# A graph layer with a mixture of experts: layer norm at the end of the feed-forward, unread matmuls in waits, stacked second blocks

**Trace summary.** How to read it: one execution, slowest core, us unless ns; L and a number is a source line. 1 busy time by engine, 2 the same in 40 slices (tenths; PEclk the granted TensorE clock), 3 DMA queues, 4 the chain that set the end, 5 groups by cost and what they waited for, 6 DMA issues and landing times. The chain is left out here.

```text
span 817.9 us, 13330 instructions
## 1 busy us (share of the span) xinstructions
PE 758.2 (93%) x4993; PEld 632.5 (77%) x4993; DVE 547.0 (67%) x937; ACT 461.2 (56%) x748; POOL 221.3 (27%) x156
## 2 busy tenths in 40 slices
PE   3998899999999979799999599979999999999994
PEld 2664688788878865599998499868889888888893
DVE  6637997979797844444222644357888788888855
ACT  5254686868687752733342523227667667676640
POOL 9340786868687750000000001300000000000022
PEclk9999899999999999899999689989999999999997
DMA  8231920000000007000000700956666776767214
GB/s 267 81 49 54 323 56 2 1 2 1 2 1 2 2 2 264 5 1 1 1 1 1 232 1 19 375 191 231 220 222 214 234 242 222 260 225 229 80 56 153
DMA packets 66460, 92.46 MB, mean 113 GB/s; under 512 B 6723, under 2 KB 44197, under 8 KB 65877
## 3 DMA queue, kind: packets, MB, share of 16 engines
q1 hardware_dynamic: 64149, 85.77, 32.1%
q0 software_dynamic: 2240, 5.76, 2.3%
HBM read 80.69 MB, written 10.82 MB: 112 GB/s over the span
## 5 line engine op out<-in xcount | busy, mean ns | idle before, releaser
L682 POOL TENSOR_TENSOR bias_exp_hi<-edge_exp_hi,mask 128x640 fp32r<-128x640 f32 x40 | 98.0, 2450 | 72.6 <-PE ps L828 32.3
L1806 PE MATMUL ps<-xT,w_hi 128*128 128x480 f32 (+7 forms) x512 | 111.1, 339 | 3.7 <-DVE w_lo L1621 3.6
L1806 PEld LDWEIGHTS ps<-xT,w_hi 128*128 128x128 f32 x512 | 83.2, 191 | 10.2 <-issue 3.8
L1621 DVE TENSOR_TENSOR w_lo<-weights_far,w_hi 128x1024 fp32r<-128x1024 f32 x64 | 78.0, 1219 | 3.1 <-ACT w_hi L1721 2.7
L1607 POOL DMA_INDIRECT weights_far<-slot_results,gate x5 | 5.2, 1034 | 272.2 <-DMA slot_results<-weights_near 271.0
L1808 PEld LDWEIGHTS ps<-xT,w_lo 128*128 128x128 f32 x512 | 74.0, 191 | 1.7
L1808 PE MATMUL ps<-xT,w_lo 128*128 128x240 f32 (+7 forms) x512 | 74.9, 269 | 0.0
L828 PE MATMUL ps<-onehot,bias_exp_hi 128*128 128x314 f32 x400 | 69.5, 320 | 5.5 <-POOL bias_exp_hi L682 5.0
L1721 ACT ACTIVATE w_hi<-weights_far 128x1024 fp32r<-128x1024 f32 x64 | 67.2, 1051 | 0.0
L828 PE MATMUL ps<-onehot,bias_exp_lo 128*128 128x314 f32 x400 | 65.3, 310 | 0.0
L828 PEld LDWEIGHTS ps<-onehot,bias_exp_hi 128*128 128x128 f32 x400 | 59.4, 193 | 6.5 <-POOL bias_exp_hi L682 5.2
(11 more groups left out here) (270 smaller groups left out, 1650.8 us busy)
## 6 DMA issues: line engine op xcount, KB each, us to landing
weights_far<-in_L_ffn_w SPq DMA_DIRECT2D x64, 512.0 KB, 5.4
weights_near<-in_L_ffn_w SPq DMA_DIRECT2D x32, 512.0 KB, 3.6
weights_near<-in_L_gnn_W SPq DMA_DIRECT2D x1, 4096.0 KB, 14.4
weights_near<-in_L_gnn_Wqkv SPq DMA_DIRECT2D x3, 1024.0 KB, 7.8
weights_ff<-in_L_gnn_W SPq DMA_DIRECT2D x1, 3072.0 KB, 13.3
weights_lo_shared<-in_L_ffn_sw SPq DMA_DIRECT2D x6, 512.0 KB, 7.7
weights_near<-in_L_ffn_sw SPq DMA_DIRECT2D x6, 512.0 KB, 6.3
slot_rows<-zeros SPq DMA_DIRECT2D x1, 2944.0 KB, 26.4
```

Of the source, the lines that this page charges most:

```text
L682: pool.tensor_tensor(to.rearrange("p t (h d) -> p t h d", h=H), e[:, b, :, :].unsqueeze(3).broadcast_to([P, CT, H, BN]), m.unsqueeze(2).br ...
L1621: dve.tensor_tensor(to[1], raw_rest[n] if v == V else raw[u][n], to[0], ALU.subtract)\
L1806: pe.matmul(both(bank, cap), w[u % 2][0][:, c, cut], xT(r)[:, c, :, :], start=c == 0, stop=False)
```

**Starting point.**

| | before |
|---|---|
| time, median of 3 runs (lowest to highest) | 819.65 us (819.62 to 820.09) |
| time of the profiled execution | 819.31 us |
| its span in the profile | 817.9 us |
| granted TensorE clock, mean | 0.967 of full speed |
| PE busy (TensorE matmuls) | 758.2 us, 93% |
| DVE busy (VectorE) | 547.0 us, 67% |
| ACT busy (ScalarE) | 461.2 us, 56% |
| POOL busy (GpSimd) | 221.3 us, 27% |

**Computes.**

```python
x = x + gnn(layernorm(x))          # attention over edges (8 heads), Wo, then a feed-forward:
    # h2 = layer_norm(h1, ln2_g, ln2_b)
    # h2 = gelu(h2 @ W1 + b1) @ W2 + b2          W1 512x2048, W2 2048x512
    # return h1 + h2
x = x + ffn(layernorm(x))          # 8 experts, each node takes the best 2:
    shared = silu(xt @ sw1) * (xt @ sw3) @ sw2       # 512x1024, 512x1024, 1024x512
    scores = xt @ gate_w.T
    _, idx = top_k(scores + biases, 2)
    p = sigmoid(top_k(scores, 2)[0]); p = p / p.sum(-1)
    h = silu(einsum('td,edh->eth', xt, w1)) * einsum('td,edh->eth', xt, w3)
    y = einsum('eth,ehd->etd', h, w2)
    out = einsum('te,etd->td', comb, y) + shared
```

**Modification.**

- `keep_awake` issues matmuls of 128 x 512 whose result nobody reads. They stand at the end of the projections, at the start and before the last turn of the attention, before the last two turns and before each turn of the second layer norm in the feed-forward, and behind the first turn of the experts.
- The layer norm ahead of the routing, its transposes, the loads of the gate and of the first shared weights, and the first half of the first shared product move from the routing stage into the end of the feed-forward's block, tile by tile. The last two `down` finish tiles 0 to 3 first. The first half of the feed-forward's first product and of the shared expert's first product wait for three tiles instead of five.
- The scores are computed as 8 rows by 2 x 314 nodes, copied by ScalarE and transposed, instead of 40 matmuls of 8 columns.
- In the experts, where a second block has at most 64 rows (experts 3 to 6), the high and low part of the hidden rows lie side by side and are one set of weights: two matmuls per block instead of three; VectorE adds the two halves of the result. `results` stands ahead of `weights_lo(v + 1, 0)`.

```diff
+def stacked(rows):
+
+    return 0 if rows > P // 2 else P // 2 if rows > P // 4 else P // 4
...
+def keep_awake(pe, bank, ident, filler, times):
+
+
+    for _ in range(times):
+        pe.matmul(bank[:, 0:D], ident[:, :], filler[:, 0:D], start=True, stop=True)
...
             back(2)
+            keep_awake(pe, psum[0], ident, iota_n, 3)
...
+            keep_awake(pe, psum[4], ident, iota_n, 3)
...
+            pe.wait_ge(inv_ready, NB - 1)
+            keep_awake(pe, psum[0], ident, iota_n, 3)
             turn(NB - 1)
             weighted_sums(NT - 1)
...
+            sp.wait_ge(split_lo, 2 * MC - 1)
+            for to, frm in ((moe1, sw1[:, 0:UW].rearrange("(c p) n -> p c n", p=P)),
+                            (moe3, sw3[:, 0:UW].rearrange("(c p) n -> p c n", p=P)),
+                            (moe2, sw2[0:UW, :].rearrange("(c p) n -> p c n", p=P))):
+                sp.dma_start(to, frm).then_inc(moe_in, 16)
...
+            def moe_measure(t):
+
                 n = own_rows(t)
                 dve.wait_ge(y_ps, t + 1)
                 dve.tensor_tensor(xs[0:n, t, :], xs[0:n, t, :], psum[t][0:n, :], ALU.add).then_inc(y_sb, 1)
+                dve.wait_ge(y_sb, t + 1)
+                o.link(dve.bn_stats(stats[:, t, :], xs[:, t, :]))
+                dve.bn_aggr(mv[:, t, :], stats[:, t, :]).then_inc(moe_mv, 1)
+
+            def moe_factors(t):
+
+                dve.wait_ge(moe_std, t + 1)
+                o.link(dve.reciprocal(rstd[:, t:t + 1], std[:, t:t + 1]))
+                dve.scalar_tensor_tensor(out=below_mean[:, t:t + 1], in0=mv[:, t, 0:1], scalar=-1.0,
+                                         in1=rstd[:, t:t + 1], op0=ALU.mult, op1=ALU.mult).then_inc(moe_scale, 1)
+
+            def moe_low(t):
+                dve.wait_ge(moe_hi, t + 1)
+                cut = slice(t * P, (t + 1) * P)
+                dve.tensor_tensor(rows_T[1][:, :, cut], psum[t][:, :].rearrange("p (c n) -> p c n", c=DC),
+                                  rows_T[0][:, :, cut], ALU.subtract).then_inc(moe_lo, 1)
+
+            for t in range(NT):
+                moe_measure(t)
+                if t:
+                    moe_factors(t - 1)
+                if t >= 3:
+                    moe_low(t - 3)
+            moe_factors(NT - 1)
+            for t in range(2, NT):
+                moe_low(t)
 
         @block.scalar
         def _(act):
@@ -1037,12 +1120,47 @@
...
+            act.wait_ge(moe_in, 48)
...
+            def moe_row(t):
+                act.wait_ge(moe_scale, t + 1)
+                act.activation(vs[:, t, :], xs[:, t, :], ACT.Identity, bias=below_mean[:, t:t + 1],
+                               scale=rstd[:, t:t + 1]).then_inc(moe_rows, 1)
+
+            def moe_high(t):
+                act.wait_ge(moe_turned, t + 1)
+                if t < NT - 2:
+                    act.activation(hT[:, :, t * P:(t + 1) * P], psum[t][:, :].rearrange("p (c n) -> p c n", c=DC), ACT.Copy)\
+                       .then_inc(moe_moved, 1)
+                act.activation(rows_T[0][:, :, t * P:(t + 1) * P], psum[t][:, :].rearrange("p (c n) -> p c n", c=DC),
+                               ACT.Copy).then_inc(moe_hi, 1)
+
...
             def turn(t):
+                if t >= NT - 2:
+                    pe.wait_ge(columns_ready, 1)
+                    keep_awake(pe, psum[7], ident, iota_n, NT - t)
...
+                    if m == 0:
+                        pe.wait_ge(rows_lo, NT if half else 3)
...
+            down(MC - 2, range(NT - 1))
+            down(MC - 1, range(NT - 1))
+            down(MC - 2, range(NT - 1, NT))
+            down(MC - 1, range(NT - 1, NT))
+            pe.wait_ge(u_sb, 2 * MC)
+            for t in range(NT):
+                keep_awake(pe, psum[7], ident, iota_n, 1)
+                pe.wait_ge(moe_rows, t + 1)
+                for c in range(DC):
+                    last = pe.transpose(psum[t][:, c * P:(c + 1) * P], vs[:, t, c * P:(c + 1) * P], ident[:, :])
+                last.then_inc(moe_turned, 1)
+            keep_awake(pe, psum[7], ident, iota_n, 2)
+            pe.wait_ge(moe_lo, 3)
+            for n in range(2):
+                pe.wait_ge(moe_split_lo, n + 1)
+                for i, (wp, xp) in enumerate(passes):
+                    for c in range(DC):
+                        last = pe.matmul(up_bank[n][:, 0:SH], w1s[n][wp][:, c, :], rows_T[xp][:, c, 0:SH],
+                                         start=i == 0 and c == 0, stop=i == 2 and c == DC - 1)
+                last.then_inc(moe_a_ps, 1)
...
+            up(0, range(1, 2))
+            pe.wait_ge(moved, NT)
+            for half in range(2):
                 for c in range(DC):
-                    last = pe.matmul(score_ps[:, t * EX:(t + 1) * EX], hT[:, c, t * P:(t + 1) * P], gate_t[:, c, :],
+                    last = pe.matmul(psum[half][0:EX, 0:SH], gate_t[:, c, :], hT[:, c, half * SH:(half + 1) * SH],
...
+            def scores():
+
+                pe.wait_ge(sc_rows_sb, 1)
+                for t in range(NT):
+                    n = own_rows(t)
+                    last = pe.transpose(score_ps[0:n, t * EX:(t + 1) * EX],
+                                        sc_rows.rearrange("e a n -> e (a n)")[:, own_cut(t)], ident[0:EX, 0:EX])
+                last.then_inc(sc_ps, 1)
+
             for m in range(1, HS):
...
                 dve.wait_ge(h_hi, v + 1)
-                dve.tensor_tensor(unit_hidden(hid_all[1], v), unit_hidden(h32_all, v), unit_hidden(hid_all[0], v),
-                                  ALU.subtract).then_inc(h_lo, 1)
+                for at, (s0, n) in zip(low_at(r), slot_blocks(r)):
+                    last = dve.tensor_tensor(hid_parts[:, v % 2, :, at:at + n], unit_hidden(h32_all, v)[:, :, s0:s0 + n],
+                                             hidden_high(v)[:, :, s0:s0 + n], ALU.subtract)
+                last.then_inc(h_lo, 1)
 
             def results(r):
                 for blk, (s0, n) in enumerate(slot_blocks(r)):
                     dve.wait_ge(y_ps, Y_DONE[r] + blk + 1)
                     wait_past(dve, y_out[blk], 16 * r)
-                    dve.tensor_copy(y_st[blk][0:n, :], psum[4 + blk][0:n, :]).then_inc(y_sb, 1)
+                    low = stacked(n)
+                    if low:
+                        dve.tensor_copy(y_st[blk][0:n, :], psum[4 + blk][low:low + n, :]).then_inc(y_low, 1)
+                        dve.wait_ge(y_low, sum(1 for i in range(r + 1) for _, k in slot_blocks(i) if stacked(k)))
+                        dve.tensor_tensor(y_st[blk][0:n, :], y_st[blk][0:n, :], psum[4 + blk][0:n, :], ALU.add)\
+                           .then_inc(y_sb, 1)
+                    else:
+                        dve.tensor_copy(y_st[blk][0:n, :], psum[4 + blk][0:n, :]).then_inc(y_sb, 1)
 
             def combine(t):
 
@@ -1676,9 +1822,9 @@
...
+    def low_at(r):
+
+        blocks = slot_blocks(r)
+        low = stacked(blocks[-1][1])
+        return [P + 2 * low, P + low] if len(blocks) > 1 and low else [CAP + s0 for s0, n in blocks]
...
-                weights_lo(v + 1, 0)
                 if u == 1 and r:
                     results(r - 1)
+                weights_lo(v + 1, 0)
...
+                    low = stacked(rows)
                     for m in range(UM):
+                        first, final = u == 0 and m == 0, u == UNITS - 1 and m == UM - 1
+                        if low:
+                            for i in ((0, 1) if first else (1, 0)):
+                                wide = low if i else 2 * low
+                                last = pe.matmul(psum[4 + blk][0:wide, :], hid_parts[:, v % 2, m, s0:s0 + wide],
+                                                 w2s[u][i][:, m, :], start=first and i == 0, stop=final and i == 0)
+                            continue
+                        ends = (0, low_at(r)[blk] - s0)
                         for i, (hp, wp) in enumerate(passes):
-                            last = pe.matmul(psum[4 + blk][0:rows, :], unit_hidden(hid_all[hp], v)[:, m, s0:s0 + rows],
-                                             w2s[u][wp][:, m, :], start=u == 0 and m == 0 and i == 0,
-                                             stop=u == UNITS - 1 and m == UM - 1 and i == 2)
+                            at = s0 + ends[hp]
+                            last = pe.matmul(psum[4 + blk][0:rows, :], hid_parts[:, v % 2, m, at:at + rows],
+                                             w2s[u][wp][:, m, :], start=first and i == 0, stop=final and i == 2)
...
             turn(0)
+            keep_awake(pe, psum[4], ident, iota_n, 4)
```

More of the change, by code:

```diff
@@ L891, in feed_forward, with first_unit, feed_forward_units @@
         h32 = [sb(f"ff_hidden{i}", [P, SRC], F32) for i in range(2)]
[L892 to L897, removed]
+        feed_forward_units(nc, sem, finished, x, W2, gate_w, biases, sw1, sw3, sw2, rows_b, rows_c, wo, w_near, w_far, xs, hT,
+                           vs, work, gate_work, small, iota_n, ident, psum, rows_T, w1s, w2s, hid, h32)
+def first_unit(w_near):
```

(103 more changed lines are left out.)

93 lines of the change are left out of this document (62 added, 31 removed).

**Effect.** Change in run time: -1.7%.

| | before | after |
|---|---|---|
| time, median (lowest to highest) | 819.87 us (819.62 to 820.72) | 806.09 us (805.70 to 807.59) |
| ratio after to before, 95% interval | | 0.9834 (0.9816 to 0.9851) |
| profiled execution, span | 817.9 us | 804.2 us |
| granted TensorE clock, mean | 0.967 | 0.996 |

A forecast was written before the change was run, and what follows sets the result against it. TensorE was taken to set the pace up to the last experts, save for three waits. Boundary 9, attention into feed-forward 3, experts' start 1.5 and stacking 3 sum to 16.5 us, so 803; predicted 803.5 us, range 796 to 811.

The forecast's parts named there:

- The boundary: Between feed-forward and shared expert: norm started tile by tile, scores and kept clock together gain about 9 us.
- 5 to 6 us up to the first shared products: Last second product to first shared products: norm behind the first finished sums, queue change moved behind it, gains 5 to 6 us.
- 1.5 for the scores: Routing scores, 5.74 us for 40 tiny matmuls before: another 1.5 us gained.
- 2 for the clock behind them: Behind the scores: 2 us gained from TensorE not falling to half its clock.
- The first shared product was forecast near 460 us: Shared expert's start: three low parts ready near 458, transposes and unread matmuls in between, so start at about 460.
- The step that TensorE would stay at its upper clock after the scores: After the scores: TensorE does not fall to half its clock, worth 2 us.
- Attention into the feed-forward: Way from attention into feed-forward, at granted clock 0.50: starting the first half at three tiles and keeping the clock gives about 3 us.
- The start of the experts: Experts' start, at granted clock 0.50 before: gain of about 1.5 us.
- Stacking: Second blocks of four experts: 32 matmuls of 0.23 us dropped, 7.4 us in all, of which 3 us counted.
- VectorE and ScalarE as the next bound: Later experts: from 737 on the chain runs through ScalarE and VectorE's weight splits of 1.23 us, which the change lightens nowhere.
- The other side: Whole kernel: unread matmuls outlast waits, low parts hold up VectorE, boundary's gain gone; ends at 823 us; chance of slower 0.04.

**Why the prediction came out as it did.**

The forecast was 803.5 us, with 796 to 811 as its range; the kernel took 806.09 us (819.87 before), faster by 13.8 us where 16.5 were summed up.

**The main cause is the layer norm moved into the end of the feed-forward, and TensorE at its upper clock behind it.** The stage from the first feed-forward product to the first second product of the shared expert gained 7.6 us (151.2 to 143.6), and without any unread matmul it was 143.5. TensorE's timeline divides the gain. The way from the last feed-forward product to the first shared one went from 14.6 to 10.8 us, by 3.8. The shared products up to the scores went from 9.7 to 8.0 us, and those behind the scores from 9.0 to 7.2, by 1.8 each, with the clock at its upper level. The scores went from 5.6 to 4.7 us. The feed-forward itself took 0.6 us more. That the 3.8 us are the overlap of the norm with the last sums was shown by a run: when VectorE had to wait for all five tiles, the way was 14.3 us, the stage 147.2 and the kernel 809.89. The other pieces are read from the timeline and were not run one by one.

For the whole kernel, with all unread matmuls taken out the changed kernel still took 809.35 us, 10.4 us under the kernel before; with unread matmuls put into the kernel before and nothing moved, it took 815.26 us, 4.5 us under it.

**The boundary, forecast at about 9 us: nearly right, and a little high.** The terms were 5 to 6 us up to the first shared products, 1.5 for the scores and 2 for the clock behind them. Measured were 5.6 (3.8 for the way and 1.8 for the first shared products), 0.9 and 1.8, less the 0.6 of the feed-forward. The first shared product was forecast near 460 us and started at 459.66, but 1.1 us of that came from the stages ahead of it, so the hit is in part luck. The step that TensorE would stay at its upper clock after the scores held (0.83 before, 1.00 after in the window from 472 to 480), but not through the unread matmuls: the clock was 1.00 there without them too. At this boundary they are worth nothing: they start the first shared product 1.0 us later after the last feed-forward one (10.8 against 9.8 us) and make the products up to the scores 1.1 us shorter (8.0 against 9.1).

**Attention into the feed-forward, forecast at 3 us: right for that way, with two terms beside it left out.** From the first product of `Wo` to the first feed-forward product the gain was 3.0 us (26.4 to 23.4). It goes with the start on three tiles (not run alone) and not with the clock: 23.7 us without unread matmuls, 26.3 in the kernel before with them. The prediction did not name the end of the attention, where the clock gave 1.6 us (the last 80 matmuls of weighted sums took 6.21 us before, 4.60 after, 6.43 without unread matmuls). Nor did it count the unread matmuls between projections and attention: six calls, at 0.9 us each (six records took 2.84 us, and a call is two of them), lengthen that way from 6.3 to 7.9 us. So a gain and a cost of 1.6 us that were both left out cancel, which is luck. (The last projection product started 1.3 us later as well, with nothing changed ahead of it; it varies so from one execution to another.)

**The start of the experts, forecast at 1.5 us.** That stage gained 1.8 us, and without unread matmuls it lost 0.8, so keeping the clock is worth 2.6 us there. In three of the experiments about 1 us of this is lost again just ahead of it, as the unread matmuls there began at the lower clock. The stage ahead gained another 1.7 us that no term forecast; it is about the size of one wait of 1.8 us for ScalarE, seen in the kernel before alone, and why it went is open.

**Stacking, forecast at 3 us: this term was mis-sized; no gain was measured.** Stacking saves 32 matmuls of 0.23 us. (They are two of the six matmuls of each second block; the prediction says one of six, but its count of 32 is right.) The prediction had this, and VectorE and ScalarE as the next bound, but took that bound to begin at 737 us, where the chain of waits of the kernel before (the chain of work followed back from the last instruction) passed to them. As soon as TensorE needs less, the bound moves forward. In the kernel after the chain runs over their weight splits from 651 us on, in experts 3 to 5 as well; with stacking taken out it does so only from 738 us. Unstacked, the changed kernel took 805.21 us against 806.09 us, the same within their spread. The proof is the pair with less work for VectorE (half of each low weight piece of the routed experts left out): 796.94 us stacked and 804.33 us unstacked, 7.4 us apart. So the matmuls' time is really saved, and with all of its work VectorE, in its exchange with ScalarE, takes it back. The stacked form also adds to VectorE: its busy time from 548 to 774 us was 189.4 us stacked and 187.5 us unstacked, of 226 us.

That TensorE's saving is 0.2325 us a matmul, whatever the rows in its weights, fits the Trainium skill: its page "TensorE: Matmul & The Clock Gate", section "Wait — 56ns, not 53.3ns?", gives the distance from one matmul to the next by the moving columns alone, 215.7 ns for 512 at 2.4 GHz. The trace agrees in kind, with 0.93 us for four stacked ones (32 to 128 columns of weights) and 2.79 us for twelve others, and is 8% above it in size.

**The other side did not happen.** The strongest way to a slower kernel was that unread matmuls outlast their waits and that the split low parts hold up VectorE. The first is seen, with 1.6 us ahead of the attention, 1.0 us at the boundary and 1 us ahead of the experts in some executions, and stays small. Of the second there is 1.9 us more work of VectorE, part of what takes back TensorE's saving.

**What to carry to other kernels.**

Where a chain of waits passes from one engine to another late in a stage, look whether the two are nearly level well before that point, as they were here: then a saving on the first counts only up to the second's pace, so take work off both (here 7.4 us appeared once VectorE had less to do). A norm or other reduction between two large products is best begun on the first finished tile, with the last product ordered so that tiles finish early: the overlap alone gave 3.6 us here and needs no help from the clock. Unread matmuls paid where TensorE would stand idle and its own products set the pace behind the wait (the end of the attention, the start of the experts). They cost 1.6 us where they ran longer than the wait and other engines set the pace behind it; count their own time first.

**What was not expected of the hardware.**

- An unread float32 matmul of 512 columns is two records in the trace; three calls in a row took 2.84 us at the upper clock, about 0.9 us a call, four times a matmul of split parts of the same size (0.2325 us).
- VectorE paced the later experts at 85% busy (67.9 of 80 us between 660 and 740 us in the kernel after), not at 100%: the chain there goes from VectorE's weight splits to ScalarE's and back, and 5.1 us in which TensorE's busy time fell short of 226 us gained nothing. That it is these handovers that leave VectorE's 15% idle is read from the chain and was not tested alone.
- Sixteen score matmuls of 314 columns left the granted clock at 1.00 afterwards, where after forty of 8 columns it was 0.58 (window from 480 to 485 us of the kernel before), though the forty kept TensorE busy by the profile.
